# A semaphore of its own for the edge products, and a new order of VectorE's work in a step

### What does this kernel compute?

```python
def _L0_gnn_ref(x, edge_index, edge_attr, W, edge_w, b):
    src, dst = (edge_index[0], edge_index[1])
    xw = x @ W
    ew = edge_attr @ edge_w
    msg = xw[src] * ew
    out = jax.ops.segment_sum(msg, dst, num_segments=x.shape[0])
    return out + b
...
x = _layernorm(x + _L0_gnn_ref(x, edge_index, edge_attr_16, ...), axis=-1)
x = _layernorm(x + _L1_gnn_ref(...), axis=-1)
x = _layernorm(x + _L2_gnn_ref(...), axis=-1)
x = _layernorm(x + _L3_gnn_ref(...), axis=-1)
```

### What does the change do?

The edge products get a semaphore `s_ew` of their own. `s_pe` counts the window sums alone, so all other waits on it go down by one. VectorE's `msg` of step n waits for the edge products of step n and no longer for the sums of step n-1; so does the load of the next edge attributes. In VectorE's step, `hots` moves up behind `msg`, then come `window_add` and `window_hot`, and then the rest as before.

```diff
-        s_pe = sem("window_and_next_ew_done")
+        s_pe = sem("window_done")
+        s_ew = sem("edge_products_done")
...
             for n in range(NH):
                 if n + NG < NH:
-                    sp.wait_ge(s_pe, n + 1)
+                    sp.wait_ge(s_ew, n + 1)
                     sp.dma_start(ea[:, n % NG, :], ea_d[n + NG]).then_inc(s_ea[n % NG], 16)
...
             def window_add(n):
                 win_at = v.value_load(win_tab[0:1, n:n + 1], min_val=0, max_val=NP)
-                v.wait_ge(s_pe, n + 2)
+                v.wait_ge(s_pe, n + 1)
...
             window_hot(0)
             for n in range(NH):
-                v.wait_ge(s_pe, n + 1)
+                v.wait_ge(s_ew, n + 1)
                 v.wait_ge(s_gath[n % NG], 16 * T8 * (n // NG) + 16 * min(T8, ET - n * T8))
                 for q in range(2):
                     nc.vector.tensor_tensor(msg[:, T8 * (n % 2) + 4 * q:T8 * (n % 2) + 4 * q + 4, :], PB[:, q, :].rearrange("p (t f) -> p t f", f=D),
                                             gath[:, T8 * (n % NG) + 4 * q:T8 * (n % NG) + 4 * q + 4, :], ALU.mult).then_inc(s_msg, 1)
+                if 0 <= n + 1 - LAG < NA:
+                    hots(n + 1 - LAG)
+                if n > 0:
+                    window_add(n - 1)
                 if n + 1 < NH:
                     window_hot(n + 1)
-                if n > 0:
-                    window_add(n - 1)
                 job_out(n - 2)
                 fold_shift(n)
                 if n % BL == 2 and n // BL < NPB:
                     split_slots(n // BL)
-                if 0 <= n + 1 - LAG < NA:
-                    hots(n + 1 - LAG)
                 fold_stats(n)
...
-            edge_products(0).then_inc(s_pe, 1)
+            edge_products(0).then_inc(s_ew, 1)
             for n in range(NH):
                 if 0 <= n - LAG < NA:
                     a_products(n - LAG, 0)
                 pe.wait_ge(s_msg, 2 * n + 2)
                 if n + 1 < NH:
-                    edge_products(n + 1)
+                    edge_products(n + 1).then_inc(s_ew, 1)
                 pe.wait_ge(s_hotw, n + 1)
```

More of the change, by code:

```diff
@@ L396, in general_sync @@
                 if k == 0:
-                    sp.wait_ge(s_pe, NH + 1)
+                    sp.wait_ge(s_pe, NH)
                     sp.wait_ge(s_msg, 2 * NH)
@@ L476, in general_dve @@
                 if k == 0:
-                    v.wait_ge(s_pe, NH + 1)
+                    v.wait_ge(s_pe, NH)
                     v.wait_ge(s_amm, 2 * NA)
@@ L1462, in _ @@
                         act.wait_ge(s_off, 5)
-                    act.wait_ge(s_pe, n + 1)
+                    act.wait_ge(s_pe, n)
                     piece_in(i, *SUMS[n + 2])
@@ L1480, in _ @@
                     if g > 0:
-                        act.wait_ge(s_pe, TURN_OF[g - 1] + 3)
+                        act.wait_ge(s_pe, TURN_OF[g - 1] + 2)
                         act.wait_ge(s_part, g)
```

### What does the profiler show before the change?

One profiled execution on the slowest core, in us unless ns is written; L12 is line 12 of the kernel. 1 busy time (PEld: TensorE's weight loads), 2 busy tenths in 40 slices (PEclk: granted clock), 3 DMA queues, 4 the chain that ended last, 5 costly groups with the idle time before them and its releaser, 6 DMA issues.

```text
span 3564.5 us, 35883 instructions
## 1 busy us (share of the span) xinstructions
PE 2302.3 (65%) x13014; PEld 1453.1 (41%) x13014; DVE 1601.0 (45%) x2521; ACT 498.0 (14%) x761; POOL 1617.7 (45%) x1695
## 2 busy tenths in 40 slices
PE   3365555565665566656566566666768699879970
PEld 2244334343443344434344334344444344545540
DVE  3255554555555545455445554545463411321136
ACT  0011111111111111111111111111110200201112
POOL 6666566556656655555555565556540200000000
PEclk6566666666667666667767767777679899889995
DMA  5122222323333333334343434343438677627641
GB/s 180 52 82 84 78 89 84 96 80 95 102 98 95 94 102 102 106 89 118 94 117 109 128 103 126 108 125 114 127 115 197 243 288 288 248 95 288 267 148 36
DMA packets 405653, 462.56 MB, mean 130 GB/s; under 512 B 160262, under 2 KB 298987, under 8 KB 405243
## 3 DMA queue, kind: packets, MB, share of 16 engines
q1 hardware_dynamic: 184686, 284.42, 22.8%
q0 software_dynamic: 54480, 112.65, 11.2%
q10 hardware_dynamic: 166332, 63.48, 7.3%
HBM read 372.09 MB, written 88.32 MB: 129 GB/s over the span
## 4 chain that ended last, share of the span: by engine, by line
another core or an unknown queue 38%; PE 35%; issue 11%; DVE 6%; ACT 6%; DMA 2%; ACTq 1%; DVEq 0%; SPq 0%
PE pb L1384 7%; PE pb L1385 7%; PE pb L1251 5%; ACT tmp L1450 5%; PE pb L1224 4%; PE pb L1214 3%; PE pb L1172 3%; PE pb L1230 2%; PE pb L1283 2%; PE pb L1359 1%; DVE big L767 1%; DVE big L769 1%; PE pb L1393 1%; ACT tmp L1523 0%
## 5 line engine op out<-in xcount | busy, mean ns | idle before, releaser
L675 POOL DMA_INDIRECT big<-xw,big x1612 | 1523.7, 945 | 1044.5 <-issue 552.5
L838 DVE TENSOR_TENSOR big<-pb,big 128x512 f32<-128x512 f32 x404 | 259.8, 685 | 1172.8 <-remote 863.5
L1224 PE MATMUL pb<-big 128*128 128x98 f16 x3136 | 274.8, 249 | 789.7 <-ACT tmp L1450 650.0
L1251 PEld LDWEIGHTS pb<-big 128*128 128x128 f32 x3232 | 525.7, 249 | 364.6 <-issue 353.4
L1251 PE MATMUL pb<-big 128*128 128x64 f32 x3232 | 566.6, 337 | 137.3 <-issue 127.7
L1450 ACT CAST tmp<-pb 128x784 f16<-128x784 f32 x392 | 318.3, 812 | 2133.1 <-remote 1503.8
L1224 PEld LDWEIGHTS pb<-big 128*128 128x128 f16 x3136 | 233.2, 124 | 865.0 <-issue 449.5
L1384 PE MATMUL pb<-big,yT 128*128 128x512 f16 (+1 forms) x1274 | 460.6, 370 | 32.0 <-DVE yT L1047 28.4
L1385 PE MATMUL pb<-big,yT 128*128 128x512 f16 (+1 forms) x1274 | 460.5, 369 | 0.0
L767 DVE TENSOR_TENSOR big<-pb,big 128x2048 f16<-128x2048 f32 x196 | 447.6, 2283 | 0.8
L1172 PE MATMUL pb<-big 64*128 64x512 f32 x808 | 321.7, 884 | 111.7 <-DVE big L838 77.9
(11 more groups left out here) (191 smaller groups left out, 1411.6 us busy)
## 6 DMA issues: line engine op xcount, KB each, us to landing
big<-at SPq DMA_DIRECT2D x24, 6272.0 KB, 17.9
at<-tmp SPq DMA_DIRECT2D x196, 392.0 KB
big<-at ACTq DMA_DIRECT2D x32, 896.0 KB
big<-xw,big POOLq DMA_INDIRECT x1612
big<-in_ea SPq DMA_DIRECT2D x202, 64.0 KB
big<-at SPq DMA_DIRECT2D x13, 896.0 KB
big<-at ACTq DMA_DIRECT2D x24, 336.0 KB
tmp<-at ACTq DMA_DIRECT2D x8, 896.0 KB
```

What stands on the lines that cost most here:

```text
L675: nc.gpsimd.indirect_dma_start(gath[:, T8 * (n % NG) + t % T8, :], None, xw_d, bass.IndirectOffsetOnAxis(ap=src_i[:, t:t + 1], axis=0)).th ...
L838: nc.vector.tensor_tensor(msg[:, T8 * (n % 2) + 4 * q:T8 * (n % 2) + 4 * q + 4, :], PB[:, q, :].rearrange("p (t f) -> p t f", f=D), gath[: ...
L1224: last = nc.tensor.matmul(PB[:, 4 + g, i * KW:i * KW + KW], hot_lo[:, at_pair, :], hot_key[:, at_pair, :], start=True, stop=True)
L1251: last = nc.tensor.matmul(PB[:, 2 + n % 2, 0:WIN], msg[:, T8 * (n % 2) + t, :], hot_win[:, T8 * (n % 2) + t, :], start=(t == 0), stop=(t = ...
```

### How long did it take before?

| | |
|---|---|
| median of 3 runs | 3573.45 us (3563.11 to 3580.49) |
| profiled execution, its own time | 3566.24 us |
| its span | 3564.5 us |
| PE busy | 2302.3 us (65%) |
| DVE busy | 1601.0 us (45%) |
| POOL busy | 1617.7 us (45%) |
| ACT busy | 498.0 us (14%) |
| mean granted clock of TensorE | 0.735 |

### What did the forecast say?

The prediction took the landing of DMAs to set the loop's pace, about 13 us a step. Of at most about 90 us gained it let 10 to 15 us through, giving 3562 us, range 3505 to 3602 us.

### Did it help?

The edit cost 3.5% of the run time.

The kernel after took 3700.45 us (median of 10 runs, 3665.69 to 3735.25), the kernel before in the same comparison 3564.69 us. The ratio is 1.0347, with a 95% interval of 1.0309 to 1.0386: slower by 3.5%. All ratios are taken over the undisturbed runs, here without one slow run of the kernel after, so they differ a little from the quotient of the two medians (1.038 here). The profiled execution of the kernel after has a span of 3685.4 us, 120.9 us more than that of before. The busy times hardly differ (GpSimd 1617.1 against 1617.7 us, VectorE 1604.5 against 1601.0 us), so the time went into waiting. The first message product starts at 68 us in both, the last at 2679.6 us before and 2799.1 us after: all of the loss, 119 us, lies in the loop, whose step went from 12.99 to 13.59 us.

A forecast was written before the change was run, and what follows sets the result against it.

The forecast's parts named there:

- What sets the pace: In the loop: neither TensorE nor VectorE is full; the landing of DMAs sets the pace, about 13 us a step.
- The size of what the change moves: VectorE's message product: starts some 2.0 us sooner, 20 times in 1200 us; at most about 90 us over the loop.
- That most of it would not reach the end: In the loop: the next gathers or stores land no sooner, so a tenth to a fifth comes through, some 10 to 15 us.
- The way to the other side: TensorE's later job delays count products and stores by 1 us every second step, at most 100 us; a third gives 3607 us.

### Why was the prediction wrong?

I forecast 3562 us, no change to speak of, with a gain as likelier than a loss. The kernel took 3700.45 us, slower by 3.5%.

The names used here: the message product is VectorE's `msg`, the product of edge products and gathered rows; the window sums are TensorE's sums of `msg`, which VectorE's window add puts into `yT`; the count products are TensorE's `a_products`, two halves a step, each of which ScalarE evicts.

**The main cause.** The message product no longer waits for the window sums of the step before, and so GpSimd, which waits for nothing but the message product, starts or carries on with its gathers earlier against TensorE's work of the step. While GpSimd issues gathers, TensorE's completions come late, by up to 23.9 us, and with the earlier start it is more often the second half of the count products that is caught. The next message product then needs some 3.8 us more after the burst: eviction, count products, edge products. That was so in 40 of 105 pauses between the gathers, which last 9.5 us in the mean, and in none of 113 before, which last 5.1 us. GpSimd's pauses grew from 578.2 to 698.5 us, 120 us of 121 us lost. Shown by runs: with the change in full, and GpSimd alone made to wait for the sums too, the kernel took 0.983 of the time of before instead of 1.035. With the message product made to wait for the sums again, 1.003. (Both on a second chip, against the kernel before there.) With the gathers left out of both kernels from step 4 on the changed kernel was 1.0% faster than the unchanged one.

**What sets the pace: wrong.** I said that landing DMAs do, because ScalarE's eviction waited 751 us and VectorE's message product 379 us for "remote". That label says only that the profile found no instruction close enough to the release. All 751 and 379 us of these waits ended with a semaphore of TensorE's. The eviction of the second half waits for no DMA, and yet it had such a wait of 17.88 us; with the gathers left out, 600 us of the loop had not one of these waits, not even on ScalarE, which never waits for a gather. A step of 12.99 us has 10.0 us of gather issues (8 at 1.25 us) and, for the rest, pauses of GpSimd. So the pace is set by a ring: message product, gathers, late completions of TensorE, next message product. This is the step that failed. Everything after it was argued for a machine that isn't there.

**The size of what the change moves: right in kind, worthless as a bound.** I said that a message product could start 2.0 us sooner in 20 steps of 1200 us, so that 90 us over the loop bound the gain, and let 10 to 15 us of them through. It does start beside the sums now. But of 493.5 us that it waited in 1200 us before, 373.9 us were left, and 117.8 us came up again as the window add's wait for the same sums. With GpSimd made to wait for the sums as well, the change gained 61 us, far more than I had let through.

**That most of it would not reach the end, and nothing worse: wrong.** I took an earlier message product as something that can only help or be hidden. It is also what lets GpSimd go on, and while that engine issues gathers the completions of another are late. My sum had nothing for an earlier start of the gathers; it cost the 120 us.

**The way to the other side: wrong mechanism.** I named TensorE's job, held up behind the comparisons, as the strongest way to a loss, and gave it 3607 us. That job is TensorE's piece of a later layer in each step, and I let it delay the count products and their stores. The new order with the old semaphore took 0.9994 of the time of before (0.9974 to 1.0014), so this delay is hidden, as I had also said of it; and with the new semaphore and the comparisons back at their old place the loss stayed (1.0394). The measured loss was larger and had another source.

**On reading matmuls.** By the Trainium skill, Perfetto Trace Analysis, section "Tensor Engine Instruction", a matmul's end in a profile is estimated from its size, and the semaphore is raised only after PSUM has acknowledged the writes. The trace of the changed kernel agrees: the window sums that started at 1515.24 us have their modelled end at 1517.24 us and raised their semaphore at 1523.85 us. A TensorE that looks done in the timeline need not be.

**A rival that the order rules out.** The Trainium skill, GPSIMD Engine Reference, section "Specifications", says that GpSimd shares its SBUF interfaces with VectorE, with contention for some VectorE instructions. If the wide comparisons directly behind the message product held up the descriptors of the gathers, the new order alone would have cost time. It did not (0.9994), and the median from the end of the message product to the first gather after a pause is 0.78 us both before and after.

**What stays open.** Why TensorE's completions are late while GpSimd issues indirect gathers. The runs show that the gathers bring it about (180 of 374 completions over 1 us late with them, 0 of 391 without), and that it ends soon after a burst: the first completion comes 2.9 us after the last gather in the median. Whether it is the making of the descriptors or the moving of the rows was not tried, nor why the start of a burst can be undisturbed: one that began at 1510.41 us still let the edge products complete in time at 1515.34 us.

### What carries over to other kernels?

Before you release an engine earlier, ask what that engine's result releases in turn, and run that on paper too: here an earlier message product cost 3.5%, because it also set GpSimd going, and with one more wait, on GpSimd, the kernel gained 1.7% instead. Read "remote" as "not explained": compare with what the instruction can wait for at all before you call it a DMA. Where a wait is a price, look in the changed kernel for the same microseconds on the next instruction before counting them as gained.

### What did the runs show of the hardware?

- While GpSimd issues indirect gathers, TensorE's completions can be late by up to 16.8 us in the kernel before and 23.9 us after. TensorE goes on starting matmuls meanwhile, though at times slowly (16 that take 2.00 us undisturbed were spread over 10.8 us), and the completions can then come together, three of them within 0.22 us. Without the gathers none is late.
- A step is 12.99 us with the gathers and 6.93 us without. Their issue alone (8 at 1.25 us, 10.0 us) takes longer than the step without them; the other 3 us are GpSimd's pauses. Without the gathers TensorE's mean granted clock was also 0.901 and not 0.735.
